# A four-layer graph network on one core: edge keys first, tables by turns, and a last pass that continues in its banks

### Which function is being tuned?

```
h = relu(layernorm(x))
W = zeros(1024, 1024).at[src, dst].add(edge_weight)       # edges with src, dst < 1024
x = x + h @ W.T + bias                                     # layer 0
h = relu(layernorm(x))
x = x + sage(sage(h))                                      # layer 1: h @ W_self + mean(h[src]) @ W_neigh + b, twice
x = x + relu(gcn(relu(layernorm(x))))                      # layer 2
x = gate(rgcn(relu(layernorm(x)), 8 edge types))           # layer 3
```

### What does the change do?

Sources and destinations have a semaphore of their own, and are cast and turned first; the spread of the first keys comes right behind, then edge weights, then types. The first sums are taken ahead of the second comparison. Quads go to the two tables strictly by turns, and the load of a block's rows begins with the other table. In the third pass tiles 3 to 9 come first; the products of tiles 0 to 2 stay in six banks, and the last pass goes on in them, so VectorE adds these once for both passes. All eight banks are used in the last pass. 14 matmuls into an unused bank stand ahead of the last pass and 6 behind it. Each tile's norm comes behind its statistics, with additions of later tiles in between, and tiles 8 and 9 are added behind the first splits of layer 1.

```diff
+HELD = 3
+HELD_IN = [0, 1, 2, 3, 4, 5]
+LAST_IN = [6, 7, 0, 1, 2, 7, 6, 5, 4, 3, 7, 6, 5, 4]
+EDGE_SEQ = [(i, n, half) for i in range(len(PASSES))
+            for n in (list(range(HELD, TILES)) + list(range(HELD)) if i == len(PASSES) - 2 else range(TILES)) for half in range(2)]
+LAST_FILL, TURN_FILL = 14, 6
 def table_of(quad):
-    return (quad + 1) % TABLES if quad else 0
+    return quad % TABLES
...
-                for i in range(TABLES):
+                for i in reversed(range(TABLES)):
                     wait_quads("w", k, i)
...
 # ScalarE
             for n in range(H1_ROWS):
                 root_of_variance(1, n)
-                if n:
-                    h_tile(1, n - 1)
-            h_tile(1, H1_ROWS - 1)
+                h_tile(1, n)
...
 # TensorE
+            def idle(products, bank):
+                for _ in range(products):
+                    mm(banks[bank][:, :], hT_hi[:, 0, 0:P], hT_hi[:, 1, 0:HALF], True, True)
...
-                    mm(bank, hi, wide_of(j, 0), k == first, False)
+                    mm(bank, hi, wide_of(j, 0), k == first and not goes_on(i, n), False)
                     mm(bank, hi, wide_of(j, 1), False, False)
-                    last = mm(bank, lo, wide_of(j, 0), False, k == end)
+                    last = mm(bank, lo, wide_of(j, 0), False, k == end and not is_held(i, n))
...
-            turn_edges()
+            turn_edges(edges_bank, 0, 0)
+            turn_edges(edges_bank, EDGE_COLS, 1).then_inc(edges_turned, 1)
             pe.wait_ge(consts, 10)
+            cast(0, 0)
+            pe.wait_ge(edge_w_in, 16 * 3)
+            turn_edges(edge_w_bank, 0, 3).then_inc(edges_turned, 1)
+            pe.wait_ge(rows_ready, 2)
+            turn_edges(types_bank, 0, 2).then_inc(edges_turned, 1)
             pe.wait_ge(keys_ready, 1)
-            cast(0, 0)
...
+            for i, n, half in EDGE_SEQ[4:]:
...
+                if (i, n, half) == (len(PASSES) - 1, 0, 0):
+                    idle(LAST_FILL, 7)
+                edge_group(i, n, half, PASSES[i])
+            idle(TURN_FILL, 2)
...
 # VectorE
-            dve.wait_ge(edges_in, 16 * 9)
-            V.tensor_copy(rows_f[:, 0, 0:3, :], rows_i[:, 0, :, :])
...
+            dve.wait_ge(edges_in, 16 * 6)
+            V.tensor_copy(rows_f[:, 0, 0:2, :], rows_i[:, 0, 0:2, :])
...
             mark(0, 0)
+            take_sums(0, 0)
+            mark(1, 1)
             with dve.Fori(0, LOOPED // 2) as i:
                 for b in range(2):
-                    mark(2 * i + b + 1, 1 - b)
-                    take_sums(2 * i + b, b)
+                    mark(2 * i + b + 2, b)
+                    take_sums(2 * i + b + 1, 1 - b)
...
-            for n in range(TILES):
-                take_edge(2, n)
-                if n < KF:
-                    split_wide_lo(EDGE_TABLE_TILES + n)
+            others = TILES - HELD
+            for i in range(others):
+                take_edge(2, HELD + i)
+                for k in range(KF * i // others, KF * (i + 1) // others):
+                    split_wide_lo(EDGE_TABLE_TILES + k)
...
-            for n in range(H1_ROWS):
+            for n, ahead, behind in ((0, ((4, 0), (4, 1)), ()), (1, ((5, 0), (5, 1)), ((6, 0),)), (2, ((6, 1), (7, 0)), ()), (3, ((7, 1),), ())):
                 take_moments(1, n)
-                if n:
-                    take_norm(1, n - 1)
-                if n < H1_ROWS - 1:
-                    take_edge(last, H1_ROWS + n)
-            take_norm(1, H1_ROWS - 1)
-            for n in range(2 * H1_ROWS - 1, TILES):
-                take_edge(last, n)
+                for tile, half in ahead:
+                    take_edge(last, tile, (half,))
+                take_norm(1, n)
+                for tile, half in behind:
+                    take_edge(last, tile, (half,))
```

More of the change, by code:

```diff
@@ L58, with is_held, goes_on, edge_bank_no @@
 PASS_USES = 2 * TILES
-EDGE_USES = PASS_USES * len(PASSES)
 EDGE_BANKS, BANKS = 4, 3
+HELD = 3
[3 more added lines that the diff above has]
+            for n in (list(range(HELD, TILES)) + list(range(HELD)) if i == len(PASSES) - 2 else range(TILES)) for half in range(2)]
+USE_NO = {u: i for i, u in enumerate(EDGE_SEQ)}
+def is_held(i, n):
+    return i == len(PASSES) - 2 and n < HELD
+def goes_on(i, n):
+    return i == len(PASSES) - 1 and n < HELD
+def edge_bank_no(i, n, half):
+    if is_held(i, n) or goes_on(i, n):
+        return HELD_IN[2 * n + half]
+    if i == len(PASSES) - 1:
+        return LAST_IN[2 * (n - HELD) + half]
+    return 3 + USE_NO[i, n, half] % EDGE_BANKS
+TAKEN_BEFORE, LAST_USE = {}, {}
+for _u in EDGE_SEQ:
+    _b = edge_bank_no(*_u)
+    if not goes_on(*_u[0:2]):
+        TAKEN_BEFORE[_u] = LAST_USE.get(_b)
+    LAST_USE[_b] = _u
 PASS_OF = {k: i for i, ks in enumerate(PASSES) for k in ks}
@@ L130 @@
 ORDER, ACC_NO = [], {}
-for _u in range(EDGE_USES):
-    ACC_NO["edge", _u] = len(ACC_NO) + 1
+for _u in EDGE_SEQ:
+    if not is_held(*_u[0:2]):
+        ACC_NO["edge", _u] = len(ACC_NO) + 1
 for _g in range(EDGE_GROUPS, GROUPS):
@@ L191 @@
 LOOPED = 12
-CODES_AT, QUADS_AT = LOOPED, LOOPED + 2
+QUADS_AT = LOOPED + 2
 FIRST_NORM_AT = {LOOPED + 6 + 2 * n: n for n in range(TILES)}
@@ L431, in build @@
         edges_in = sem("edges_in")
+        types_in = sem("types_in")
         edge_w_in = sem("edge_w_in")
@@ L548, in wide_free, with edge_bank @@
             return (wide_used, (KF - 1) * (q - 2) + k + 1) if k < KF - 1 else (group_done, done_no(TILES * (q + 1) - 1))
-        def edge_bank(use):
-            return banks[3 + use % EDGE_BANKS]
+        def edge_bank(i, n, half):
+            return banks[edge_bank_no(i, n, half)]
         def bank_of(*use):
@@ L559, in taken_before @@
                 return taken(ORDER[at - BANKS])
-            return acc_done, ACC_NO["edge", max(u for u in range(EDGE_USES) if u % EDGE_BANKS == at)]
+            return acc_done, ACC_NO["edge", LAST_USE[3 + at]]
         def taken(use):
@@ L574, in taken @@
             return evicted, staged(group) + 1
-        def edge_use(i, n, half):
-            return PASS_USES * i + 2 * n + half
         def x1_made(n):
-            return acc_done, ACC_NO["edge", edge_use(len(PASSES) - 1, n, 1)]
+            return acc_done, ACC_NO["edge", (len(PASSES) - 1, n, 1)]
         def strip(tensor, part, n):
@@ L602, in _ @@
         def _(sp):
-            for i, a in enumerate((src, dst, etype)):
+            for i, a in enumerate((src, dst)):
                 sp.dma_start(rows_i[:, 0, i, :], a[0:P * P].rearrange("(t p) -> t p", p=P)).then_inc(edges_in, 16)
+            sp.dma_start(rows_i[:, 0, 2, :], etype[0:P * P].rearrange("(t p) -> t p", p=P)).then_inc(types_in, 16)
             sp.dma_start(rows_f[:, 0, 3, :], eweight[0:P * P].rearrange("(t p) -> t p", p=P)).then_inc(edge_w_in, 16)
@@ L635, in load_rows @@
                         j = 2 * k + half
-                        if j >= SLOTS and i == 0:
+                        if j >= SLOTS and i == TABLES - 1:
                             sp.wait_ge(*wide_free(j - SLOTS))
@@ L817, in scatter @@
                 link = added[name][j]
-                if q in (0, 2):
+                if q < TABLES:
                     pool.wait_ge(zeroed[name][j], 16 if name == "w" else 16 * TILES)
@@ L1011, in _ @@
             act.wait_ge(consts, 2)
-            for i, a in enumerate((src, dst, etype)):
+            for i, a in enumerate((src, dst)):
                 turned_rows(act, rows_i[:, 1, i, :], a, edges_in)
+            turned_rows(act, rows_i[:, 1, 2, :], etype, types_in)
             turned_rows(act, rows_f[:, 1, 3, :], eweight, edge_w_in)
@@ L1110, in sum_equal, with turn_edges @@
                 last.then_inc(stat_done, 1)
[L1112 to L1124, removed]
+            def turn_edges(bank, at_col, rows):
+                mm(bank[:, at_col:at_col + P], rows_f[:, 0, rows, :], ident_f[:, :], True, True, is_transpose=True)
+                return mm(bank[:, at_col + P:at_col + EDGE_COLS], rows_f[0:LAST_ROWS, 1, rows, :],
+                          ident_f[0:LAST_ROWS, 0:LAST_ROWS], True, True, is_transpose=True)
             def count_quads():
@@ L1175, in edge_group @@
             def edge_group(i, n, half, ks):
-                use, m = edge_use(i, n, half), ROWS[n]
-                bank = edge_bank(use)[0:m, :]
+                m = ROWS[n]
+                bank = edge_bank(i, n, half)[0:m, :]
                 first, end = PASSES[i][0], PASSES[i][-1]
-                if ks[0] == first and use >= EDGE_BANKS:
-                    pe.wait_ge(acc_done, ACC_NO["edge", use - EDGE_BANKS])
+                before = TAKEN_BEFORE.get((i, n, half))
+                if ks[0] == first and before:
+                    pe.wait_ge(acc_done, ACC_NO["edge", before])
                 for k in ks:
@@ L1186, in edge_group @@
                         pe.wait_ge(turned_lo, KF * (c + 1))
-                    if n == 0:
+                    if n == (HELD if i == len(PASSES) - 2 else 0):
```

(65 more changed lines are left out.)

### What did one profiled run look like?

How to read it: one execution, slowest core, us unless ns; L and a number is a source line. 1 busy time by engine, 2 the same in 40 slices (tenths; PEclk the granted TensorE clock), 3 DMA queues, 4 the chain that set the end, 5 groups by cost and what they waited for, 6 DMA issues and landing times.

```text
span 2574.5 us, 32303 instructions
## 1 busy us (share of the span) xinstructions
PE 2496.0 (97%) x11758; PEld 1978.2 (77%) x11758; DVE 1230.5 (48%) x2258; ACT 861.7 (33%) x1724; POOL 1339.2 (52%) x1078
## 2 busy tenths in 40 slices
PE   7679899999999999999999999999999999999999
PEld 3348677887888878888888888888888887888877
DVE  7785867233341452374111010344454446777676
ACT  4541230221212113213121111333333335788742
POOL 5888888888777200000777400344344444666467
PEclk9889999999999999999999999999999999999999
DMA  6653532356322251372432222455555555667644
GB/s 199 172 144 58 129 34 34 65 104 152 50 58 64 94 174 45 114 246 83 159 99 92 81 81 81 151 159 165 168 162 163 160 166 162 191 206 224 173 152 139
DMA packets 186527, 331.77 MB, mean 129 GB/s; under 512 B 73080, under 2 KB 73960, under 8 KB 186374
## 3 DMA queue, kind: packets, MB, share of 16 engines
q1 hardware_dynamic: 102038, 236.92, 27.2%
q0 software_dynamic: 84160, 92.80, 17.8%
q10 hardware_dynamic: 176, 0.06, 0.0%
HBM read 241.10 MB, written 88.56 MB: 128 GB/s over the span
## 4 chain that ended last, share of the span: by engine, by line
PE 76%; POOL 14%; issue 4%; DMA 3%; DVE 1%; ACT 0%; ACTq 0%; SPq 0%; DVEq 0%; POOLq 0%
PE bank L1083 76%; POOL atab L823 8%; POOL wtab L823 6%; DMA atab<-cnt_a,idx 1%; DMA land<-atab 1%; DMA wtab<-wsum,idx 1%; DMA raw<-in_L_gnn_weight 0%; DVE same L1392 0%; DMA rows_i<-in_edge_type 0%; DVE counts L1578 0%; DMA ytab<-stage 0%; DMA msg<-ytab,row_r 0%; DVE wide L1519 0%; DVE hT_lo L1510 0%; DVE in_tile L1365 0%
## 5 line engine op out<-in xcount | busy, mean ns | idle before, releaser
L1083 PE MATMUL bank<-wide,hT_hi 128*128 128x512 f32 (+1 forms) x5440 | 1697.9, 393 | 15.5 <-DVE wide L1519 10.4
L1083 PEld LDWEIGHTS bank<-wide,hT_hi 128*128 128x128 f32 (+1 forms) x5440 | 999.3, 186 | 248.8 <-issue 11.7
L1083 PE MATMUL bank<-wide,hT_lo 128*128 128x512 f32 (+1 forms) x2720 | 1063.5, 391 | 0.0
L858 POOL DMA_INDIRECT msg<-ytab,row_r x352 | 388.8, 1105 | 586.2 <-DVE split L1671 340.6
L1083 PEld LDWEIGHTS bank<-wide,hT_lo 128*128 128x128 f32 (+1 forms) x2720 | 504.7, 186 | 117.9
L1519 DVE TENSOR_TENSOR wide<-raw,wide 128x512 fp32r<-128x512 f32 x272 | 186.0, 703 | 490.6 <-ACT wide L936 490.3
L948 ACT ACTIVATE stage<-bank 128x512 f32<-128x512 f32 (+1 forms) x180 | 107.3, 596 | 661.9 <-PE bank L1083 654.6
L823 POOL DMA_INDIRECT atab<-cnt_a,idx x157 | 265.1, 1688 | 50.1 <-issue 49.1
L1671 DVE SCALAR_TENSOR_TENSOR split<-msg,inv_r,split 128x512 fp32r<-128x512 f32 x352 | 261.2, 749 | 41.2 <-ACT one_hot L1000 31.4
L1654 DVE TENSOR_TENSOR acc<-bank,acc 128x512 f32 x176 | 121.6, 691 | 292.1 <-PE bank L1083 290.0
L823 POOL DMA_INDIRECT wtab<-wsum,idx x132 | 213.2, 1615 | 62.0 <-issue 38.2
(11 more groups left out here) (198 smaller groups left out, 1852.6 us busy)
## 6 DMA issues: line engine op xcount, KB each, us to landing
ytab<-stage SPq DMA_DIRECT2D x144, 256.0 KB, 2.8
raw<-in_L_gnn_weight SPq DMA_DIRECT2D x128, 256.0 KB, 5.3
counts_raw<-atab SPq DMA_DIRECT2D x30, 640.0 KB, 4.3
land<-atab SPq DMA_DIRECT2D x30, 640.0 KB, 6.0
x<-acc SPq DMA_DIRECT2D x27, 512.0 KB, 5.2
atab<-zeros SPq DMA_DIRECT2D x20, 640.0 KB
wtab<-zeros SPq DMA_DIRECT2D x2, 4096.0 KB, 17.9
raw<-wtab SPq DMA_DIRECT2D x32, 256.0 KB, 3.8
```

What stands on the lines that cost most here:

```text
L858: pool.indirect_dma_start(out=msg[:, i % MSG_SLOTS, :], out_offset=None, in_=ytab[half], in_offset=bass.IndirectOffsetOnAxis(ap=row_r[:, t ...
L1083: return nc.tensor.matmul(o, l, r, start=start, stop=stop, **kw)
```

### What were the times without the change?

| what | value |
| --- | --- |
| median of three runs | 2581.62 us |
| the profiled execution: its time, its span | 2576.24 us, 2574.5 us |
| TensorE busy | 2496.0 us (97%) |
| VectorE busy | 1230.5 us (48%) |
| GpSimd busy | 1339.2 us (52%) |
| chain that ended last: TensorE, GpSimd | 76%, 14% |
| TensorE busy in 0 to 180 us | 126.4 us |
| TensorE busy in 180 to 300 us | 113.1 us |
| TensorE busy in 300 to 320 us | 15.1 us |

### What happened to the run time?

New time over old: 0.9978, so close to no change.

| what | before | after |
| --- | --- | --- |
| median of 12 runs | 2581.69 us (2579.17 to 2583.11) | 2575.54 us (2573.0 to 2578.23) |
| ratio, 95% interval | | 0.9978 [0.997, 0.9985] |
| the profiled execution: its time, its span | 2576.24, 2574.5 us | 2575.24, 2573.5 us |

The change takes 6.15 us off. The spans of the two traces differ by only 1.0 us, since the profiled execution of before was quicker than all of its timed runs; a second trace of it is among the experiments. So the traces are compared stage by stage, not by their spans.

The account below looks back on a forecast made before the run. TensorE, nearly always busy from about 180 us, was taken as the bound: reaching the second layer 4.4 + 1.3 + 0.5, about 6 us, earlier, and perhaps 1 us of a later wait, gave 2574.8 us, range 2570.5 to 2579.5.

Parts of the forecast that it names:

- 4.4, 1.3, 0.5 and 1 us: Gains forecast: earlier last pass 4.4 us, full-speed first products 1.3, norms right behind statistics 0.5, later wait for counts perhaps 1.
- GpSimd's chain would bring the last rows of the edge matrix 6 us earlier: Start-up: first index about 4 us earlier and a 2.04 us wait gone bring the last rows some 6 us earlier.
- TensorE's comparisons would gain about 1 us: Start of layer 0: TensorE's own comparisons gain an estimated 1 us, since VectorE now waits once for the first sums.
- The last pass would start near 285 us, with no dropped clock: Before the last pass: TensorE arrives about 282 us, runs 14 idle products (3 us), starts near 285, not 289.52: 4.4 us.
- In the last pass the speed would save 1.3 us and norms right behind statistics 0.5: Last pass: first products, formerly at half speed, save 1.3 us; norms, which set the transposes' start, save perhaps 0.5 us.
- A later wait for counts would go, for 1 us: After the second layer's transposes start: perhaps 1 us more gained from a later wait for counts.

### Why was the prediction right on the time, and where a step missed?

The kernel went from 2581.69 to 2575.54 us, 6.15 us off, where 2574.8 was forecast. (The terms of the forecast, 4.4, 1.3, 0.5 and 1 us, add up to 7.2 us, which would give 2574.4.) Main cause: TensorE, nearly always busy from there on, reaches the second layer 6.4 us earlier (its transposes start at 304.28 us instead of 310.70). With the three traces that have the code of before up to there (310.70, 312.73 and 313.57 us) and the two that have the code of the change (304.28 and 305.43), it is 5.3 to 9.3 us. By the traces most of that comes from the start-up: alone it brought the transposes to 305.08 us, and the time down by 3.5 us. The rearranged last passes alone brought them to 308.31 us and took 2.5 us off; by time alone the two cannot be ranked.

- *GpSimd's chain would bring the last rows of the edge matrix 6 us earlier.* They are taken up 5.8 us earlier (281.49 instead of 287.31 us), but not by GpSimd alone. Before, VectorE came to them from its additions without a pause; with only the last passes changed it was free, and took them up 1.85 us sooner, behind the old chain. The chain's own gain was 7.3 us at its second quad and 3.9 us at its end, since the 128 adds between took 3.5 us longer (248.9 instead of 245.4 us; why is not shown). The rest is VectorE's.
- *TensorE's comparisons would gain about 1 us.* This step missed. The keys had waited for the load of the types, cast at 8.01 us; without them they are cast at 4.58, the first comparison starts 6.2 us earlier (3 forecast), and even after VectorE's wait of 2.54 us for the first sums layer 0 begins at 173.11 instead of 176.87 us, 3.8 us earlier. In the three other traces with the new start-up it begins at 171.3 to 171.4 us, 5.5 us earlier.
- *The last pass would start near 285 us, with no dropped clock.* In the traced execution of the change it started at 283.63, 5.9 us earlier (4.4 forecast), at full speed, and the 14 idle products ran in time that would have been a wait. That was in part luck: in a second trace of the same code TensorE came to the products 1.6 us sooner, still waited 1.94 us behind them, and the clock of the first 10 us of the pass was 0.83. Without the products it was 0.66, and the transposes came at 306.86 us, 2.6 us later than in the one trace and 1.4 later than in the other. The kernel without them took 2575.0 us, no more than with them; the runs cannot resolve a gain of 1.3 us.
- *In the last pass the speed would save 1.3 us and norms right behind statistics 0.5.* These terms were too large. From the start of the last pass to the transposes it is 20.65 us instead of 21.18, 0.5 us less where 1.8 were forecast. The waits for additions shrank to 0.89 and 1.04 us, and TensorE's products were through after 17.7 us instead of 21.2. But the norms, which before were ready just when the products ended (ScalarE's rows at 310.47 us, the products at 310.70), now end the pass alone: the transposes start 2.9 us behind the last product, six idle products of 1.54 us and a wait of 1.39 us.
- *A later wait for counts would go, for 1 us.* This step missed. The wait grew from 1.3 to 3.0 us, and the clock fell behind it: a lead of 6.35 us at the first of the sums is 2.85 us at the last. The cause is ten loads of 256 KB that are issued ahead of a load of counts, which then takes 9.6 us to land. With the ten moved behind the counts that wait was gone, no load of counts took over 6.2 us, and the change took 2570.07 us (2577.73 for the kernel before with the same move). The Trainium skill, "DMA: Bandwidth & Descriptors", section "Queues, rings and completion order", says that SyncE has one row of rings, one ring on each of the 16 DMA engines, whose descriptors are consumed in ring order, though a later one may finish its write first. The 9.6 us against 6.2 agree, but they would with a mere sharing of the engines too: in 570 to 580 us these were busy 0.99 of the time in the change and 0.57 with the ten moved. Which of the two it was, the runs do not separate.

So the sum came out near the time by luck in part, since misses cancelled twice. The last pass started earlier than forecast and then gained less, which gave 6.4 us at the transposes where 6.2 were summed up; and the later wait, which was to give 1 us, took some of the lead back. What stays open: two profiled executions of the unchanged kernel before differ by 5.1 us at the end, of which 2.9 lie ahead of 320 us; the rest is spread over later stages, and what sets it in a given execution was not tried. The quicker of the two, which is the one compared with the change above, was quick there too: from the last of the sums to the wait near 2450 us it took 1808.8 us, and the seven other traces 1809.5 to 1811.7. No single pair of spans shows the gain.

### What carries over to other kernels?

Follow a lead through the stages behind it, at two or three marks in both traces: where it shrinks, a wait has grown, and that wait is the next thing to mend (here one line, which took the change from 6.15 us below the kernel before to 10.5 us below it). Loads that are not needed soon should not be issued ahead of ones that are. An input that only a later step needs should not share its semaphore with those that the first step needs. And where two traces of one kernel differ by as much as the gain, more than one trace is needed before a stage is given its share.

### What did the runs show of the hardware?

The clock behind a wait is not the same from run to run. Four traces have the same wait of 4.04 or 4.05 us ahead of the last pass. In the first 10 us of that pass the granted clock was 0.83 in two of them (the kernel before, and the kernel with the new start-up alone), and the pass took 21.1 to 21.2 us up to the transposes; it was 0.66 in the other two (the kernel before profiled once more, and the kernel before with the ten loads moved), and the pass took 23.0 to 23.2 us. A wait of 3.03 us that ends between 2446 and 2456 us stands in all eight traces. In the 10 us behind it the clock was 0.83 to 0.86 in seven of them, and 1.00 in the change with the ten loads moved, which needed 122.4 us from there to its end where the change needed 124.0.
